# GRU and FitzHugh-Nagumo scan on 8 cores: update-gate input terms of later steps computed behind the first GRU step's sums, late input rows from step 7

## The diff under test

Ahead of the update gate's state sums, only the first 8 steps' columns (64 of 256) of its four input rows are computed, all four into one bank. The other 192 columns are computed behind those sums, two rows to each of the banks `x_b0` and `x_b1`, and ScalarE moves them to `gi` at the ends of steps 0 and 1. VectorE waits for them ahead of step 8. The rows' loop begins two iterations (four steps) later; a loop of two iterations without rows stands ahead of it, and the one behind it is two iterations shorter.

```diff
@@ tensor engine @@
-            for n in range(HALF_ITEMS, ITEMS):
-                input_item(n)
+            update_rows(cur[1][0], range(KC), FIRST_STEPS)      # slice(0, CB): 64 columns
             for k in range(KC):
                 pe.wait_ge(whh_lo_done, 2 * KC + k + 1)
                 gru_sums(z_b, 0, 1, k == 0, [(i, k) for i in range(KC)], z_sum if k == KC - 1 else None)
+            pe.wait_ge(gi_done, 2)
+            for j in range(2):
+                update_rows(x_b[j], range(2 * j, 2 * j + 2), LATER_STEPS)   # slice(CB, CX): 192 columns
             pe.wait_ge(cpl_lo_done, KC)
-            pe.wait_ge(gi_done, ITEMS)
+            pe.wait_ge(gi_done, 5)
             stage(0)
...
             forget(0, 3)
+            with pe.Fori(0, (ROWS_FROM - LOOP_FROM) // UNROLL):
+                two_steps()
             with pe.Fori(0, MG) as m:
                 two_steps(m)
-            with pe.Fori(0, (LOOP_TO - GI_LOOP_TO) // UNROLL):
+            with pe.Fori(0, (LOOP_TO - ROWS_TO) // UNROLL):
                 two_steps()
@@ scalar engine @@
+            def update_gates(bank, rows, cols, sums):
+                act.wait_ge(gi_sum, sums)
+                width = cols.stop - cols.start
+                for j, i in enumerate(rows):
+                    row = ROW_Z + i
+                    last = nc.scalar.activation(gi[:, 0, row, cols], bank[:, j * width:(j + 1) * width], ACT.Identity,
+                                                bias=gi_bias[:, row:row + 1], scale=X_INV)
+                last.then_inc(gi_done, 1)
...
                 if k == 1:
-                    input_gates(4)
-                    input_gates(5)
+                    update_gates(cur[1][0], range(KC), FIRST_STEPS, 2 * ITEMS)
...
                 next_p_term(t, 4, q[3])
-                m, late = divmod(t - LOOP_FROM - 1, UNROLL)
+                if t < 2:
+                    update_gates(x_b[t], range(2 * t, 2 * t + 2), LATER_STEPS, 2 * ITEMS + 2 * t + 2)
+                m, late = divmod(t - ROWS_FROM - 1, UNROLL)
@@ vector engine @@
             low_coupling(0)
-            dve.wait_ge(gi_done, ITEMS)
+            dve.wait_ge(gi_done, 5)
             update_low(0)
...
+                if t + 1 == STEPS:
+                    dve.wait_ge(gi_done, 7)
                 if more:
                     update_low(t + 1)
```

More of the change, by code:

```diff
@@ L63, in gru_fhn @@
     LOOP_FROM, LOOP_TO = 2, T - 2
-    GI_LOOP_TO = LOOP_FROM + UNROLL * MG
+    ROWS_FROM = LOOP_FROM + 2 * UNROLL
+    ROWS_TO = ROWS_FROM + UNROLL * MG
+    assert ROWS_TO < T // 2
     c, Z_UNIT, H, PN = rk4_coefficients()
@@ L193, in gate_cols @@
             return gi[:, g // HALF_T, row:row + rows, g % HALF_T * B:(g % HALF_T + 1) * B]
+        FIRST_STEPS, LATER_STEPS = slice(0, CB), slice(CB, CX)
         item_banks = [*x_b, *cur[0], *cur[1]]
@@ L221, in _, with input_row @@
         def _(pe):
-            def input_row(out_cols, half, w_hi, w_lo, start):
+            def input_row(out_cols, half, w_hi, w_lo, start, cols=slice(0, CX)):
                 for k in range(KC):
-                    hi, lo = xhi[:, half, k, :], xlo[:, half, k, :]
+                    hi, lo = xhi[:, half, k, cols], xlo[:, half, k, cols]
                     for e, (wp, xp) in enumerate(((w_hi(k), hi), (w_hi(k), lo), (w_lo(k), hi))):
@@ L236, in input_item, with update_rows @@
                               lambda k: wih[1][:, k, m * P:(m + 1) * P], j == 0)
+            def update_rows(bank, rows, cols):
+                width = cols.stop - cols.start
+                for j, i in enumerate(rows):
+                    m = KC + i
+                    input_row(bank[:, j * width:(j + 1) * width], 0, lambda k: wih[0][:, k, m * P:(m + 1) * P],
+                              lambda k: wih[1][:, k, m * P:(m + 1) * P], j == 0, cols)
             def late_input_row(m):
@@ L388, in input_gates @@
                 last.then_inc(gi_done, 1)
+            def update_gates(bank, rows, cols, sums):
+                act.wait_ge(gi_sum, sums)
+                width = cols.stop - cols.start
+                for j, i in enumerate(rows):
+                    row = ROW_Z + i
+                    last = nc.scalar.activation(gi[:, 0, row, cols], bank[:, j * width:(j + 1) * width], ACT.Identity,
+                                                bias=gi_bias[:, row:row + 1], scale=X_INV)
+                last.then_inc(gi_done, 1)
             def late_input_gates(m):
-                act.wait_ge(gi_sum, 2 * ITEMS + m + 1)
+                act.wait_ge(gi_sum, 2 * ITEMS + KC + m + 1)
                 row = late_row(m)
@@ L547, in candidate_input @@
                 pool.wait_ge(rhn_done, g + 1)
-                pool.wait_ge(gi_done, 2 * ITEMS // 3 if g == 0 else ITEMS if g < HALF_T else ITEMS + MG)
+                pool.wait_ge(gi_done, 4 if g < HALF_T else 7 + MG)
                 nc.gpsimd.tensor_tensor(npre[:, :, :], rhn[:, :, :], gate_cols(ROW_N, KC, g), ALU.add).then_inc(npre_done, 1)
@@ L757, in _ @@
                     dve.wait_ge(hn_bias_done, 1)
-                    dve.wait_ge(gi_done, ITEMS // 3)
+                    dve.wait_ge(gi_done, 2)
                     reset_low(0)
@@ L801, in _ @@
                     if t + 1 == HALF_T:
-                        dve.wait_ge(gi_done, ITEMS + MG)
+                        dve.wait_ge(gi_done, 7 + MG)
                     reset_low(t + 1)
```

## The computation

```python
# GRU: B = 64 rows, T = 64 steps, D = 512 features
def cell(h, x):
    gi = x @ W_ih + b_ih                 # input terms, 3 * 512 wide: reset, update, candidate
    gh = h @ W_hh + b_hh
    r = sigmoid(i_r + h_r); z = sigmoid(i_z + h_z)
    n = tanh(i_n + r * h_n)
    return (1 - z) * n + z * h
x = x + scan(cell, cond, x)              # residual
# FitzHugh-Nagumo: one RK4 step per t, driven by x[t]; each of its 4 stages has
#   dq = q - q**3/3 - p + drive + tanh(q) @ coupling.T + bias
x = x + scan(rk4_step, (cond, cond), x)  # clipped q is the output
```

## Baseline

| quantity | value |
|---|---|
| median of 3 runs | 474.88 us (474.36 to 475.83) |
| the profiled execution's own time | 473.93 us |
| its span (slowest core, core 1) | 472.1 us; all cores 468.6 to 472.1 |
| PE busy | 412.0 us (87%), 14624 matmuls |
| weight loads (PEld) busy | 400.2 us (85%) |
| DVE busy | 429.8 us (91%) |
| ACT busy | 296.7 us (63%) |
| POOL busy | 221.6 us (47%) |
| mean granted TensorE clock, core 1 | 0.972 |
| chain that ended last | PE 73%, DVE 16%, ACT 4%, issue 3% |

### Profiler output for the unedited kernel

The page is one execution under the profiler, slowest core; times in us unless marked ns, Lnnn a source line. Parts: engine busy times, 40 slices in busy tenths (PEclk is TensorE's granted clock), DMA queues, the critical chain, the costliest instruction groups (busy, mean ns, idle before and its releaser), DMA issues.

```text
span 472.1 us, 37247 instructions; the slowest of 8 cores (468.6 to 472.1 us)
## 1 busy us (share of the span) xinstructions
PE 412.0 (87%) x14624; PEld 400.2 (85%) x14624; DVE 429.8 (91%) x3429; ACT 296.7 (63%) x2039; POOL 221.6 (47%) x914
## 2 busy tenths in 40 slices
PE   0776969999999999999889888899888898888894
PEld 0676868999999999999889888889888898888894
DVE  2677986999999999999999999999999999999996
ACT  3675554666666666666666666666666666666663
POOL 0002663554455444544555454555454555455553
PEclk9997798999999999999999999999999999999996
DMA  6970000000000000000000000000000000000000
GB/s 149 327 240 3 6 3 3 1 13 1 1 1 1 13 1 1 1 13 1 3 5 1 13 1 1 1 13 1 1 2 0 13 1 1 1 13 1 1 1 13
DMA packets 5835, 10.21 MB, mean 22 GB/s; under 512 B 896, under 2 KB 1920, under 8 KB 5760
## 3 DMA queue, kind: packets, MB, share of 16 engines
q1 hardware_dynamic: 5760, 9.47, 6.8%
HBM read 8.42 MB, written 1.05 MB: 20 GB/s over the span
## 4 chain that ended last, share of the span: by engine, by line
PE 73%; DVE 16%; ACT 4%; issue 3%; DMA 2%; SPq 1%; POOL 1%; POOLq 0%; DVEq 0%
PE cur L275 39%; PE rn_b L249 10%; PE rn_b L251 10%; PE x_b L227 5%; DVE part L597 4%; DVE q L597 3%; PE z_b L251 3%; PE z_b L249 3%; ACT mov L417 3%; PE cur L227 2%; DMA wih_raw<-in_w_ih 2%; DVE mov L677 2%; DVE lin L597 2%; DVE z L597 1%; DVE base L597 1%
## 5 line engine op out<-in xcount | busy, mean ns | idle before, releaser
L275 PE MATMUL cur<-mov,cpl_lo 128*128 128x32 f16 x4096 | 143.6, 177 | 36.1 <-ACT mov L417 33.2
L275 PEld LDWEIGHTS cur<-mov,cpl_lo 128*128 128x128 f16 x4096 | 122.7, 96 | 42.2 <-ACT mov L417 38.7
L275 PE MATMUL cur<-mov,cpl_hi 128*128 128x32 f16 x4096 | 147.1, 177 | 0.9 <-DVE mov L677 0.9
L275 PEld LDWEIGHTS cur<-mov,cpl_hi 128*128 128x128 f16 x4096 | 126.0, 96 | 1.6 <-DVE mov L677 1.3
L249 PE MATMUL rn_b<-hmov,whh_lo 128*128 128x32 f16 x2048 | 118.6, 176 | 0.0
L251 PE MATMUL rn_b<-hmov,whh_hi 128*128 128x32 f16 x2048 | 118.6, 176 | 0.0
L417 ACT ACTIVATE mov<-q 128x16 f16<-128x16 f32 x384 | 80.3, 209 | 50.9 <-DVE q L597 46.2
L249 PEld LDWEIGHTS rn_b<-hmov,whh_lo 128*128 128x128 f16 x2048 | 108.5, 96 | 0.0
L251 PEld LDWEIGHTS rn_b<-hmov,whh_hi 128*128 128x128 f16 x2048 | 108.4, 95 | 0.0
L597 DVE SCALAR_TENSOR_TENSOR part<-cur,base 128x16 f32<-128x16 f32 x512 | 86.4, 174 | 11.8 <-PE cur L275 11.2
L677 DVE TENSOR_TENSOR mov<-t,mov 128x16 f16<-128x16 f32 x512 | 90.8, 177 | 5.9
(11 more groups left out here) (78 smaller groups left out, 804.0 us busy)
## 6 DMA issues: line engine op xcount, KB each, us to landing
wih_raw<-in_w_ih SPq DMA_DIRECT2D x12, 256.0 KB, 8.5
whh_raw<-in_w_hh SPq DMA_DIRECT2D x12, 256.0 KB, 8.8
xr<-in_x SPq DMA_DIRECT2D x2, 512.0 KB, 9.8
cpl_raw<-in_coupling SPq DMA_DIRECT2D x4, 256.0 KB, 12.0
out<-y SPq DMA_DIRECT2D x8, 128.0 KB, 2.0
vecs<-in_vecs SPq DMA_DIRECT2D x1, 14.0 KB, 1.8
h<-in_cond SPq DMA_DIRECT2D x1, 16.0 KB, 7.3
```

The source lines that it names most:

```text
L275: return nc.tensor.matmul(slot[:, cols], wp[:, k, m * P:(m + 1) * P], t[:, k, cols], start=start, stop=False, skip_group_check=True)
```

## On the chip

New time over old: 0.9908, so faster.

The changed kernel took 469.93 us (median of 7 runs, 468.96 to 472.42) and the kernel before 474.36 us (7 runs, 473.83 to 475.83). The ratio is 0.9908, with a 95% interval of 0.9885 to 0.993: 4.4 us less. The forecast was 469.1 us with a range of 466.8 to 472.0.

What follows compares the result with a forecast made beforehand. The prediction saw two waits as the cost: VectorE's for the update gate's input terms and PE's for GpSimd's split. 1.2 + 0.7 + 4.2 = 6.1 us, taken as 5.8 for ACT's moves: 469.1 us, range 466.8 to 472.0.

Steps and rivals of the forecast that it cites:

- PE comes 5.4 us sooner to the stage behind the first late row: First late row, moved from step 3 to 7: no wait for GpSimd's split of x; net 4.2 us after 0.5 and 0.7.
- the row's price later: Later step that takes the moved row: an iteration with a row takes 13.45 us against 12.9 without; 0.5 us given back.
- 0.7 us for step 4: Step 4: the last split now delays it and may let the clock dip there; 0.7 us given back.
- The divided columns let VectorE go on 2.06 us earlier: Ahead of the first stage: four rows of 64 columns end near 32.8 us, taking the 2.06 us wait off VectorE's path.
- PE needs 3.9 us for the other 192 columns: Ahead of stage 0: 48 matmuls behind sums ending near 35.4; PE free at 39.4 instead of 40.59, so 1.2 us gained.
- the prediction's own way to slower: Prologue: low clock makes the 192 columns take 7.9 us, stage 0 2.8 us late; with dips about 477 us; slower 0.03.
- Its other half: Steps up to the seventh: without rows in steps 3 and 5 the clock dips in each, at 0.8 us or more.
- A warm first step: First step: PE's idle 2.92 us ahead of the stage are gone, after which the clock was 0.50; 0.7 us gained.
- ACT's moves of the later columns in steps 0 and 1: ScalarE in steps 0 and 1: should mostly fit its idle time; for them the 6.1 us sum is taken as 5.8.
- The 1.9 us that the prediction gave to the prologue and the first step: Prologue and first step: 1.2 us from an earlier stage 0 and 0.7 us from a warm first step.

## Afterwards

### Why the prediction came out right, and where its sum was off

The main cause is the first late input row. In the kernel before it stood in step 3, where PE on the slowest core waited 3.16 us for GpSimd to split the last quarter of x, had its clock fall to half in that wait (0.50 in 71 to 73 us) and then took 2.74 us for a row that costs 1.32 later. With the rows moved to step 7 and nothing else changed, the kernel took 470.08 us against 473.74 on the same chip: 3.7 us, where the whole change gave 4.4 (469.93 against 474.36). With the rows left in step 3 but reading a half of x that was split long before, it took 470.37 us. The two runs agree within their spread, and on full-clock cores the way from step 0 to step 4 takes 28.85 us without the wait and 28.63 us with the rows moved, against 33.17 before. So it is the wait that cost, not the place of the row.

Step by step:

- *PE comes 5.4 us sooner to the stage behind the first late row, less 0.5 us for the row's price later and 0.7 us for step 4: 4.2 us.* Right in size for the core that it was read from. In the kernel before, the stage behind the row started at 73.88 us, though its tanh was done by 68.5: 5.4 us. By the traces of the slowest cores the lead grows from 0.16 us in step 3 to 4.3 us in step 30, when all 12 rows are done in both kernels (the spans end 3.9 us apart). But the slowest core is an extreme: from step 3 to step 4 the kernel before takes 11.5 us on cores 0, 1 and 3, where the row took 2.74 us, and only 10.8 to 11.1 on the other five, where it took 1.85 to 2.20; the kernel with the rows alone moved takes 7.0 to 7.2 on every core. So most cores gain 0.5 to 0.8 us less than the core behind the forecast, and with the rows alone moved the medians gave 3.7 us. Step 4 did give back 0.56 us, but not through the clock, which was 1.00 in 68 to 76 us with the rows alone moved: GpSimd's last split (an operation of 0.67 us) runs beside VectorE's subtraction for the tanh's low part, which then takes 0.68 us instead of about 0.2. The timelines of the changed kernel, GpSimd's and then VectorE's, show the two side by side:

```profile
70.17 0.67 POOL L559 TENSOR_TENSOR xlo<-x_scaled,xhi 128x256 f16<-128x256 f32 x1
```

```profile
70.20 0.68 DVE L703 TENSOR_TENSOR mov<-t,mov 128x16 f16<-128x16 f32 x1
...
70.90 0.22 DVE L703 TENSOR_TENSOR mov<-t,mov 128x16 f16<-128x16 f32 x1
```

  The Trainium skill, "SBUF — State Buffer", section "SBUF: two separate sides", says that VectorE and GpSimd share a pair of ports under an exclusive lock and that the loser blocks for the other's whole instruction, also where VectorE's operation has two SBUF inputs and GpSimd's reads SBUF. The 0.68 us beside 0.67 agree with that; no run here took the split away to show it.
- *The divided columns let VectorE go on 2.06 us earlier.* Right: between the two slowest cores its first update-gate operation moved from 37.79 to 35.56 us, and 0.13 us of that is weights that came sooner.
- *PE needs 3.9 us for the other 192 columns and starts stage 0 at 39.4, 1.2 us sooner.* Right at full clock, and missed on the slowest core. There the matmuls took 5.96 us, because the granted clock was 0.50 (1.2 GHz) from 34 us to past 39, and stage 0 began at 41.25 us, where the slowest core before had it at 40.59. What the forecast left out is that the cores differ. It was read from a core that had kept the full clock, while five of the eight cores of the kernel before ran the update gate's rows partly at half clock as well (48 matmuls in 7.09 us, where the other three took 5.43). With each core's time counted from its first matmul of these rows, the profiled executions give:

  | kernel | clock in the update gate's rows | cores | to the start of stage 0, us | to the tanh ahead of step 0's last stage, us |
  |---|---|---|---|---|
  | before | full | 0, 1, 3 | 9.1 | 15.2 |
  | before | partly half | 2, 4, 5, 6, 7 | 10.8 | 16.7 to 16.8 |
  | changed | full | 2, 3, 4, 7 | 7.9 | 13.2 to 13.4 |
  | changed | partly half | 0, 1, 5, 6 | 9.5 to 9.9 | 14.8 to 15.2 |
  | changed, spare matmuls | full | all | 7.9 | 13.2 |

  At full clock stage 0 comes 1.2 us sooner, the forecast size; among the cores with the low clock it comes 0.9 to 1.3 us sooner. The comparison of the two slowest cores has a full-clock core before and a half-clock core after, and so shows a loss. The low clock was the prediction's own way to slower; it came true on half of the cores, and the matmuls took 5.96 us instead of the 7.9 named there. Its other half, a clock that dips in each step up to the seventh, did not come: on the slowest core the mean clock was 0.72 to 0.81 between 46 and 60 us, much as before the change (0.71 to 0.78), and 1.00 from there to the first late row. With PE kept busy from 29 to 35 us by spare matmuls all eight cores kept the full clock, stage 0 began at 39.15 us on the slowest core, and the kernel took 467.4 us, a ratio of 0.9871 to the kernel before where the changed kernel had 0.9908. That the clock was the missing term is shown by that trace; its worth in time, some 2 us, is less sure, as the intervals of the two ratios touch.
- *A warm first step gives 0.7 us.* Right: from the start of stage 0 to the tanh ahead of the step's last stage the slowest core took 46.55 - 41.25 = 5.30 us, where that before took 46.69 - 40.59 = 6.10. So between the two slowest cores the later start and the faster step cancel but for 0.14 us.
- *ACT's moves of the later columns in steps 0 and 1 mostly fit its idle time.* Right for step 0: they took 0.71 us at 47.22, and the next tanh still waited 0.42 us for its input.

The divided columns alone, with the rows left in step 3, took 472.9 us against 473.74, ratio 0.9983 with an interval of 0.9958 to 1.0008. The 1.9 us that the prediction gave to the prologue and the first step are not shown in that time. They are there at an equal clock, 2.0 us by the table at full clock and 1.5 to 2.0 at the low one, but the slowest core need not have the same clock before and after. The mean of the eight cores' spans tells more: 470.5 us before, 469.0 with the columns divided, 467.0 with the rows moved; 465.8 with both, in the runs beside the 474.36 us (where the kernel before had 470.3 in its profiled execution); and 464.2 with the spare matmuls on top. By that mean the divided columns alone give 1.5 us. The slowest core of the changed kernel is one on which the low clock and weights that arrive late meet. In its profile the 48 matmuls began at 33.7 us on core 4, at full clock, with a span of 463.3 us, and at 35.45 on core 0, at half clock, with 468.2. So both large terms of the forecast were there, and both were smaller in the time than on the core they were read from: 3.7 us of 4.2 for the late rows and 0.8 us of 1.9 for the prologue and the first step, by medians. Together that is 4.5 us, beside the 4.4 measured.

The Trainium skill, "TensorE: Matmul & The Clock Gate", section "Part 1: The HAM clock gate", says that the clock is set by how busy PE has been lately, and that the watch over it runs freely, so that the point of change differs from run to run. This case's traces agree: one program, one execution, and four cores at 0.50 beside four at 1.00 in the same stretch, and none below 1.00 there once spare matmuls filled PE's idle time.

Not tried: whether spare matmuls in only one of PE's two idle stretches would do, and whether they would help the kernel before as well, though five of its cores ran these rows partly at half clock too.

### What to carry to other kernels

Before a wait is priced by its length, look at what the engine does after it: here a wait of 3.2 us cost PE another 1.4 us at half clock on the slowest core. Look at every core before a number is taken from one: the slowest core's profile had the full clock where five of the eight had not. Where work is moved behind sums that trickle in with their weights, it may run at half clock, so price it at both levels and expect the slowest of several cores to draw the worse one; matmuls that nobody reads, put into the idle stretch, can be worth more than they cost. Work that is needed only later should stand where its inputs are surely ready.

### What was not expected of the hardware

The low clock in the prologue differs from core to core of one execution, and both kernels have it. Both have the same idle stretch of PE of 2.4 us ahead of the update gate's rows on their slowest cores. On that of the kernel before, core 1, 48 matmuls of 256 columns followed it at 1.00 throughout (5.43 us); on that of the changed kernel, core 0, 48 matmuls of 64 columns and groups of 8 with gaps followed, and the mean clock fell to 0.74 in 31.4 to 34.0 us and to 0.50 behind. That does not put the low clock down to the narrow matmuls: with 256 columns the same window had 0.50 on core 5 of the kernel before, and with 64 columns it had 1.00 on core 3 of the changed one. Which core gets which clock stays open. Matmuls of 192 columns started every 0.16 us at the low clock and every 0.083 us at the full one, those of 64 columns every 0.03 us.
